# Gathered rows turned by VectorE instead of TensorE in the experts of a fused attention, mixture-of-experts and recurrence kernel

**Profiler page.** One profiled execution on the slowest core, in us unless ns is written; L12 is line 12 of the kernel. 1 busy time (PEld: TensorE's weight loads), 2 busy tenths in 40 slices (PEclk: granted clock), 3 DMA queues, 4 the chain that ended last, 5 costly groups with the idle time before them and its releaser, 6 DMA issues.

```text
span 1388.8 us, 36608 instructions
## 1 busy us (share of the span) xinstructions
PE 1349.2 (97%) x12548; PEld 1132.0 (82%) x12548; DVE 926.1 (67%) x2284; ACT 702.4 (51%) x1886; POOL 571.9 (41%) x1080
## 2 busy tenths in 40 slices
PE   7999999999999999999999999999999999999995
PEld 6888888787887878787878789877888888888885
DVE  4888888486245464545455543366888888888764
ACT  4666666313444434443444454344566666666653
POOL 3566565314111111111111010655777777777443
PEclk9999999999999999999999999999999999999998
DMA  5443444253111111111111112441121112111000
GB/s 160 120 119 115 117 130 131 73 177 128 42 43 39 50 43 43 43 50 43 39 46 43 38 45 93 148 150 58 46 64 48 59 59 71 48 53 54 10 9 31
DMA packets 106743, 99.88 MB, mean 72 GB/s; under 512 B 14208, under 2 KB 97920, under 8 KB 106560
## 3 DMA queue, kind: packets, MB, share of 16 engines
q1 hardware_dynamic: 98944, 78.92, 18.4%
q0 software_dynamic: 6240, 17.05, 4.3%
q10 hardware_dynamic: 1376, 1.57, 0.3%
HBM read 63.68 MB, written 33.82 MB: 70 GB/s over the span
## 4 chain that ended last, share of the span: by engine, by line
PE 91%; DVE 3%; issue 2%; ACT 2%; POOL 1%; DVEq 0%; DMA 0%; ACTq 0%; POOLq 0%
PE wa_P L1224 10%; PE wa_Y L1236 6%; PE wa_qv L1224 6%; PE wa_Z L1236 5%; PE wa_xk L1224 4%; PE la_E L1726 4%; PE la_G L1599 3%; PE wa_Y L459 2%; PE la_E L1841 2%; PE wa_xk L510 2%; PE wa_S L1120 2%; PE wa_S L446 2%; PE wa_qv L519 2%; PE la_E L1731 2%; PE wa_qv L522 2%; PE la_O L1599 2%
## 5 line engine op out<-in xcount | busy, mean ns | idle before, releaser
L1058 POOL DMA_INDIRECT slot_xa<-xn,source x60 | 61.5, 1024 | 444.1 <-PE wa_Z L1210 358.2
L1094 ACT COPY lane_w<-w 128x256 f32 x204 | 78.9, 387 | 55.5 <-issue 53.1
L1224 PE MATMUL wa_P<-ex_xT,lane_w 128*128 128x256 f32 (+1 forms) x476 | 98.1, 358 | 0.1
L1224 PEld LDWEIGHTS wa_P<-ex_xT,lane_w 128*128 128x128 f32 x476 | 80.4, 190 | 11.8 <-issue 3.2
L1094 DVE COPY lane_w<-w 128x256 f32 x204 | 58.4, 286 | 45.4 <-issue 37.6
L1893 DVE TENSOR_TENSOR la_em<-la_E,consts 128x512 f32<-128x512 f32 x128 | 79.1, 681 | 4.2 <-PE la_E L1841 3.9
L2203 POOL DMA_INDIRECT la_a<-yg,place x64 | 65.3, 1020 | 37.9 <-issue 14.4
L1418 POOL TENSOR_TENSOR la_ln_rs<-la_ln_ve,consts 128x1 f32<-128x1 f32 x128 | 74.3, 581 | 10.7
L1268 ACT COPY ex_yo<-wa_Y 128x256 f32<-128x256 f32 x34 | 12.7, 372 | 125.1 <-PE wa_Z L1236 107.3
L1111 DVE COPY stage<-w 128x768 f32 (+1 forms) x96 | 50.6, 527 | 28.2 <-issue 27.5
L1414 POOL TENSOR_SCALAR la_ln_ve<-la_ln_mv 128x1 f32<-128x1 f32 x128 | 29.5, 230 | 96.1 <-DVE la_ln_mv L1407 89.7
(11 more groups left out here) (369 smaller groups left out, 3938.0 us busy)
## 6 DMA issues: line engine op xcount, KB each, us to landing
w<-in_w SPq DMA_DIRECT2D x32, 320.0 KB, 3.7
yg<-ex_yo SPq DMA_DIRECT2D x26, 256.0 KB, 2.1
w<-in_w SPq DMA_DIRECT2D x16, 384.0 KB, 4.3
wa_xa<-in_x SPq DMA_DIRECT2D x32, 128.0 KB, 2.1
x<-wa_xo SPq DMA_DIRECT2D x32, 128.0 KB, 1.7
xn<-wa_xn SPq DMA_DIRECT2D x32, 128.0 KB, 1.9
xn1T<-wa_x1T SPq DMA_DIRECT2D x32, 128.0 KB, 2.1
tables<-ex_cs SPq DMA_DIRECT2D x16, 256.0 KB, 2.0
```

What stands on the lines that cost most here:

```text
L1058: e.indirect_dma_start(xa[q][:], None, xn1, bass.IndirectOffsetOnAxis(ap=source[:, i:i + 1], axis=0)).then_inc(S[f"xa{q}"], 16)
L1094: (e.tensor_copy(dst, src) if k else e.copy(dst, src)).then_inc(S[done], 1)
L1224: o = e.matmul(hb[m % len(hb)][:, x * w:(x + 1) * w], lanes[:, m % RING, k, x * P:(x + 1) * P], xT[n % 2][:, k, 0:w], start=(k == 0), stop ...
```

**Old kernel.**

| | before |
|---|---|
| median of 3 runs | 1389.19 us (1386.36 to 1390.15) |
| profiled execution | 1390.61 us, span 1388.8 us |
| granted TensorE clock | 0.993 of full speed |
| PE busy | 1349.2 us (97%) |
| PEld busy (weight loads) | 1132.0 us (82%) |
| DVE busy | 926.1 us (67%) |
| ACT busy | 702.4 us (51%) |
| POOL busy | 571.9 us (41%) |
| chain that ended last | PE 91%, DVE 3%, issue 2%, ACT 2%, POOL 1% |

**Reference program.**

```python
def _L0_ffn_ref(x, gate_w, w1, w2, w3, sw1, sw2, sw3):   # layer 2
    xt = x.reshape(-1, D)
    scores = jax.nn.softmax(xt @ gate_w.T, axis=-1)
    topk_w, topk_i = jax.lax.top_k(scores, 2)
    comb = jnp.zeros((T, 8)).at[jnp.arange(T)[:, None], topk_i].add(topk_w)
    y = jnp.zeros_like(xt)
    for e in range(8):                                    # hidden width 704
        y = y + comb[:, e:e + 1] * _swiglu(xt, w1[e], w2[e], w3[e])
    return y.reshape(B, S, D) + _swiglu(x, sw1, sw2, sw3)

x = x + _layernorm(_L0_attn_ref(_layernorm(x), ...))      # layer 1: attention in windows of 64
x = x + _layernorm(_L0_ffn_ref(_layernorm(x), ...))       # layer 2: experts
x = x + _layernorm(_L1_attn_ref(_layernorm(x), ...))      # layer 3: causal linear attention
x = x + _layernorm(_L1_ffn_ref(_layernorm(x), ...))       # layer 4: recurrence over 64 steps
```

**Patch.** The rows of a slot are gathered by quarters. The DRAM tensor of the normalised rows is read as rows of 64 floats, and four indirect DMAs bring a slot: the one of number a puts into partition 32b+i the quarter b of the token 32a+i. To that end the features of a row are stored in another order (`by_half`), and the index list `source` has four columns for a slot, made by 16 small matmuls (`spread`) on TensorE and one operation on VectorE. With this layout one 32x32-block transpose on VectorE for a slot (`turned`) gives `xT` in SBUF. The transposes on TensorE and the copies on ScalarE are gone. VectorE turns the rows of the next job behind unit 1, beside the output product. Four of the jobs of one slot come first, then the 26 pairs, then the other four. A gather waits until the last job that used its own buffer is turned; the gathers of a mixed slot come behind those of the job. The angle tables and a part of the fills of the mixed slots move to unit 1.

```diff
@@ -265,6 +266,7 @@
     bA, bB, bC, bR, pfx, ptot, psrc = bqv, bxk, bS[:, 0], bS[:, 1], bP[:, 0], bP[:, 1], bY
+    pspread = bY[:, P:P + SPLIT * SLOTS].rearrange("p (a n) -> p a n", a=SPLIT)
     with memory(nc, "sr") as (sb, ps):
...
@@ -315,6 +317,9 @@
         return b // 2 % 2 * 4 + b // 4 * 2 + b % 2
+    def by_half(xn):
+        return xn[:].rearrange("p (c k) -> p k c", k=KC)
...
@@ -428,6 +433,15 @@
+    def spread(e):
+        e.wait_ge(V["slot"], 1)
+        for a in range(SPLIT):
+            for b in range(SPLIT):
+                o = e.matmul(pspread[BLOCK * b:BLOCK * b + BLOCK, a], ident[:, BLOCK * a:BLOCK * a + BLOCK],
+                             slot_token[:], start=True, stop=True)
+        o.then_inc(V["spread"], 1)
     def tensor(e):
...
@@ -476,7 +490,7 @@
                 for k in range(KC):
-                    o = e.transpose(bP[:, 0, k * P:(k + 1) * P], B[i % 2]["xn1"][:, k * P:(k + 1) * P], ident)
+                    o = e.transpose(bP[:, 0, k * P:(k + 1) * P], by_half(B[i % 2]["xn1"])[:, k], ident)
                 o.then_inc(S["x1p"], 1)
...
@@ -550,6 +564,8 @@
         for q in range(EARLY, NG + 1):
+            if q == FIRST_HOT + 4:
+                spread(e)
             for g in tile(q, 0, NG):
...
@@ -564,7 +580,6 @@
                 e.wait_ge(V["src"], 1)
-                ex_tensor(e, "first")
             result(e, q - 1)
...
@@ -772,10 +787,12 @@
                 weigh()
+                e.wait_ge(V["mm"], G)
+                e.tensor_scalar(slot_token[:], psrc[:, 0:SLOTS], float(T // 2), None, ALU.add).then_inc(V["slot"], 1)
                 owners()
             if q == FIRST_HOT + 3:
-                e.wait_ge(V["mm"], G)
-                e.tensor_scalar(source[:], psrc[:, 0:SLOTS], float(T // 2), None, ALU.add).then_inc(V["src"], 1)
+                e.wait_ge(V["spread"], 1)
+                e.tensor_scalar(source[:], pspread, float(SPLIT), K["quarter"], ALU.mult, ALU.add).then_inc(V["src"], 1)
         e.wait_ge(V["src"], 1)
...
@@ -823,7 +840,8 @@
                     e.wait_ge(S[f"xno{i % 2}"], 16 * (i // 2))
-                norm_apply(e, S, "3", i, d["ln3"], XO[i % RO][:], d["xn1"][:])
+                norm_apply(e, S, "3", i, d["ln3"], chunks(XO[i % RO][:], KC),
+                           by_half(d["xn1"]))
             for i in tile(s, 3, NT):
...
@@ -1022,11 +1040,22 @@
+        LEAD = ONES // 2
+        ORDER = (*range(PAIRS, PAIRS + LEAD), *range(PAIRS), *range(PAIRS + LEAD, JOBS))
+        def is_pair(n):
+            return ORDER[n] < PAIRS
         def width(n):
-            return R if n < PAIRS else P
+            return R if is_pair(n) else P
         def slots_of(n):
-            return (2 * n, 2 * n + 1) if n < PAIRS else (PAIRS + n,)
+            return (2 * ORDER[n], 2 * ORDER[n] + 1) if is_pair(n) else (PAIRS + ORDER[n],)
+        def ticks_of(n):
+            first = sum(len(slots_of(j)) for j in range(n))
+            return tuple(range(first, first + len(slots_of(n))))
...
@@ -1043,27 +1072,45 @@
+        quarters = xn1.rearrange("t (b n) -> (t b) n", n=KC * BLOCK)
+        def gather(e, rows_in, slot, done):
+            for a in range(SPLIT):
+                e.indirect_dma_start(rows_in[:, a * KC * BLOCK:(a + 1) * KC * BLOCK], None, quarters,
+                                     bass.IndirectOffsetOnAxis(ap=source[:, a, slot:slot + 1], axis=0)).then_inc(done, 16)
+        def lane(n):
+            return (0, 1) if is_pair(n) else (n % 2,)
+        def uses(q, n):
+            return sum(q in lane(j) for j in range(n))
+        def last_use(q, n):
+            return max([j for j in range(n) if q in lane(j)], default=-1)
         def gpsimd(e, n0, n1):
             for n in range(n0, n1):
-                for i in slots_of(n):
-                    for m in mixed(i, 0):
+                for q, i in zip(lane(n), slots_of(n)):
+                    if last_use(q, n) >= 0:
+                        e.wait_ge(S["xT"], last_use(q, n) + 1)
+                    gather(e, xa[q], i, S[f"xa{q}"])
+                for h in ticks_of(n):
+                    for m in mixed(h, 0):
                         if m >= 1:
-                            e.wait_ge(S["mxTp"], m)
-                        e.indirect_dma_start(M["xa"], None, xn1, bass.IndirectOffsetOnAxis(
-                            ap=source[:, SLOTS + m:SLOTS + m + 1], axis=0)).then_inc(S["mxa"], 16)
-                if n >= 1:
-                    e.wait_ge(S["xTp"], n)
-                for q, i in enumerate(slots_of(n)):
-                    e.indirect_dma_start(xa[q][:], None, xn1, bass.IndirectOffsetOnAxis(
-                        ap=source[:, i:i + 1], axis=0)).then_inc(S[f"xa{q}"], 16)
+                            e.wait_ge(S["mxT"], m)
+                        gather(e, M["xa"], SLOTS + m, S["mxa"])
         def sync(e, n0, n1):
             for n in range(n0, n1):
                 i, q = slots_of(n)[0], width(n) // P
                 e.wait_ge(S["yo"], n + 1)
                 e.dma_start(yg[i * P:(i + q) * P, :].rearrange("(q p) c -> p q c", p=P), yo[:, 0:q]).then_inc(S["yst"], 16)
-                for h in slots_of(n):
+                for h in ticks_of(n):
                     for m in mixed(h, 5):
...
@@ -1123,17 +1170,12 @@
-            for m in mixed(h, 0):
-                e.wait_ge(S["mxa"], 16 * m + 16)
-                if m >= 1:
-                    e.wait_ge(S["myo"], m)
-                for k in range(KC):
-                    o = e.transpose(mb[1][:, k * P:(k + 1) * P], M["xa"][:, k * P:(k + 1) * P], K["ident"])
-                o.then_inc(S["mxTp"], 1)
             for m, n in fill_of(h):
                 e.wait_ge(S["mst"], len(FILLS) * m + n + 1)
                 if n == 0:
                     e.wait_ge(S["mxT"], m + 1)
+                    if m >= 1:
+                        e.wait_ge(S["myo"], m)
                 if n == 2:
...
@@ -1199,16 +1238,27 @@
+        def turned(e, dst, rows_in):
+            return e.transpose(dst.rearrange("p k (a i) -> p a k i", i=BLOCK),
+                               rows_in.rearrange("p (a i k) -> p a k i", k=KC, i=BLOCK))
         def rows_turned(e, n):
-            for q in range(width(n) // P):
-                e.wait_ge(S[f"xa{q}"], 16 * (n + 1))
+            for q in lane(n):
+                e.wait_ge(S[f"xa{q}"], 16 * SPLIT * uses(q, n + 1))
             if n >= 2:
-                e.wait_ge(S["yo"], n - 1)
-            for q in range(width(n) // P):
-                for k in range(KC):
-                    o = e.transpose(yb[q][:, C + k * P:C + (k + 1) * P], xa[q][:, k * P:(k + 1) * P], K["ident"])
-            o.then_inc(S["xTp"], 1)
+                e.wait_ge(S["h"], UNITS * (n - 1))
+            for x, q in enumerate(lane(n)):
+                o = turned(e, xT[n % 2][:, :, x * P:(x + 1) * P], xa[q][:])
+            o.then_inc(S["xT"], 1)
+        def mixed_turned(e, h):
+            for m in mixed(h, 0):
+                e.wait_ge(S["mxa"], 16 * SPLIT * (m + 1))
+                if m >= 1:
+                    e.wait_ge(S["mh1"], m)
+                turned(e, M["xT"], M["xa"]).then_inc(S["mxT"], 1)
...
@@ -1238,8 +1288,6 @@
         def tensor(e, part):
-            if part == "first":
-                rows_turned(e, 0)
             if part == "last":
...
@@ -1248,17 +1296,9 @@
                     if u == 2:
-                        mixed_products(e, slots_of(n)[0])
-                    if u == 3 and n + 1 < JOBS:
-                        rows_turned(e, n + 1)
-                    if u == UNITS - 1 and n < PAIRS:
-                        mixed_products(e, slots_of(n)[1])
-        def rows_copied(e, n):
-            e.wait_ge(S["xTp"], n + 1)
-            for q in range(width(n) // P):
-                o = e.copy(xT[n % 2][:, :, q * P:(q + 1) * P], chunks(yb[q][:, C:2 * C], KC))
-            o.then_inc(S["xT"], 1)
+                        mixed_products(e, ticks_of(n)[0])
+                    if u == UNITS - 1 and is_pair(n):
+                        mixed_products(e, ticks_of(n)[1])
...
@@ -1288,7 +1328,6 @@
                 later.wait(e)
-                rows_copied(e, 0)
                 for m in range(AHEAD):
...
@@ -1309,16 +1348,15 @@
                     fetch(e, m + AHEAD, 0, "wa")
+                    if u == 1:
+                        for h in ticks_of(n):
+                            tables_on_scalar(e, h)
                     if u == 1 and n >= 1:
                         result_copied(e, n - 1)
                     if u == 2:
-                        mixed_copies(e, slots_of(n)[0])
-                        tables_on_scalar(e, slots_of(n)[0])
-                    if u == 3 and n + 1 < JOBS:
-                        rows_copied(e, n + 1)
-                    if u == UNITS - 1 and n < PAIRS:
-                        mixed_copies(e, slots_of(n)[1])
-                        tables_on_scalar(e, slots_of(n)[1])
+                        mixed_copies(e, ticks_of(n)[0])
+                    if u == UNITS - 1 and is_pair(n):
```

(42 more changed lines are left out.)

**Forecast.** TensorE was taken as the bound, with VectorE's work free if in time. Gains of 14.3 and 2.2 us, less 1.5 and 0.5 us, gave 14.5 us, so 1374.7 us, between 1367 and 1384 us.

**Outcome.** New time over old: 1.0034, so close to no change.

The kernel after takes 1392.47 us (median of 8 runs, 1390.91 to 1397.68), the kernel before 1389.04 us (8 runs): a ratio of 1.0034, 95% interval 1.0018 to 1.0049. A gain of 14.5 us was forecast; the time rose by about 3.4 us.

A forecast was written before the change was run, and what follows sets the result against it.

The forecast's parts named there:

- the bound that gave GpSimd the room: Expert stage: eight gathers for a pair take 8.3 us, some 12 with a mixed slot, against about 16 us.
- The saving: Expert jobs: transposes removed from TensorE, 0.43 us for each of 26 pairs and 0.22 us for 14 slots, give 14.3 us.
- TensorE is busy 477 of 479 us: From 341 to 820 us TensorE is the bound, busy 477.25 of 479.00 us, so work leaving its order shortens the time.
- The waits of 1.21 and 1.04 us in the jobs of one slot: Idle where mixed-slot fills held VectorE up; fills now lie under the longer pairs, which gives back 2.2 us.
- the 2 us for the index list and the start: Added: 16 small matmuls, about 1.5 us, and about 0.5 us at the start, where first gathers wait for them.
- the bound of 1 us: VectorE: 66 block transposes, even at 1 us each, would bring it only to 311 of 479 us.
- the copies of ScalarE were off the path: Expert stage: the copies taken from ScalarE were not on the path; no gain was put in for them.
- The slower case that was named: Gathers or block transposes cost two to three times that; rows late some 1 us in 26 pairs: 1401 us; slower 0.07.
- the 16.5 us that were to be had: Expert stage: the forecast gains before costs, 14.3 us of transposes and 2.2 us of idle waits.

**Why the prediction was wrong.**

What was forecast: the transposes that leave TensorE give 14.3 us and two short waits 2.2 us, the index list and the start cost 2 us; VectorE and GpSimd have the room; 1374.7 us. Measured were 1392.47 us against 1389.04 us.

- The main cause of the outcome is the number of gather instructions, 264 in place of 66 in the expert stage. With one gather for each slot and all else as in the changed kernel it took 1379.5 us, 13.0 us less. With four gathers for each slot as the one change to the old kernel it took 1403.6 us, 14 us more, and 1402.1 us, 11 us more, when the four brought 32 rows each, so that the rows were no more than before. (Such differences compare medians of two series and are good to 1 or 2 us.)
- The step that failed was the bound that gave GpSimd the room: eight gathers for a pair at 1.04 us are 8.3 us, some 12 us with a mixed slot, against about 16 us of a pair job. In the steady stretch it holds: from 431 us on VectorE never waited for rows. But it was read from the steady stretch only. A gather comes every 1.25 us, with the 0.30 us of issue that the 1.04 us leave out, so a pair takes 10.0 us, and from one turn to the next 12.2 us pass; and at the start the jobs are the short ones of about 8 us. The first four pairs were turned 6.0, 4.3, 3.3 and 3.8 us late, GpSimd having begun the gathers of the first only at 365 us, behind 87 semaphore clears. VectorE works in order, so the gate product that TensorE needed stood behind the late turn. TensorE lost 3.5 us there, 0.9 us in the second pair, 3.0 us at the first mixed slot, and 1.7 us by a clock that fell to 0.79 of full speed behind the first wait. With the clears spread, and the first pair's gathers ahead of them, the kernel took 1389.3 us, 3.1 us less.
- A term was missing: GpSimd's drain at the program's end. It rose from 7.05 to 9.99 us, and nothing follows it, so all 2.9 us are in the time. A drain placed between the stages brought the last one to 6.05 us and the changed kernel to 1388.6 us, 3.9 us less.
- The saving was right as a time of TensorE and too large as a gain. The transposes take 0.43 us a pair and 0.22 us a slot, and TensorE is busy 13.4 us less. But in the six jobs that hold the first part of a mixed slot, 0.65 us of transposes stood in front of matmuls that wait for VectorE's copies anyway (a wait of 0.20 us once in the old kernel, 0.5 to 1.2 us six times with the transposes gone and few gathers, 5.0 us in all; VectorE reached the end of the copies 7.0 us behind the start of the unit in both, in the job compared). That TensorE is busy 477 of 479 us, as the forecast had it, does not say that each piece of it is on the path. With two of the four copies moved to unit 1 the changed kernel took 1387.8 us, 4.7 us less.
- The waits of 1.21 and 1.04 us in the jobs of one slot went, as forecast; but about 1.5 us came in the first leading job (0.67, 0.54 and 0.24 us), where VectorE has copies of weights between its gate products; that these are the cause is read from the timeline and was not tested. Without any leading jobs the kernel took 1391.2 us, so as they stand they gain nothing.
- Too large was the 2 us for the index list and the start: the 16 matmuls hold TensorE for 0.60 us, and the wait before the last unit of the shared expert grew by 0.44 us.
- Right: a block transpose of 128x256 takes 0.40 to 0.45 us on VectorE, under the bound of 1 us, and VectorE has the room; the copies of ScalarE were off the path. The Trainium skill, VectorE: DVE Perf Modes, "The three transpose paths", says that VectorE transposes blocks of 32x32 each for itself and not a whole 128x128 tile. The trace does not contradict it: one such transpose for a slot, 0.43 us, does all the turning once the rows come by quarters, and the quarters are what made the change dear.
- The slower case that was named, rows late by some 1 us in each of 26 pairs, since gathers or transposes cost two to three times as much, had the right mechanism in the wrong place, and for another reason than it named: four pairs were late, not 26, and one gather cost no more than before.
- The two profiles have nearly the same span (1388.8 and 1389.1 us), but that of the changed kernel is the fastest of its eight executions (1390.91 us), and it began the experts 1.4 us earlier, in part because the other had a clock of 0.83 from 10 to 20 us and it had 1.00. The medians are to be compared, not the spans.

The losses: 2.9 us of drain, 9.1 us at the first pairs and the first mixed slot (3.5 + 0.9 + 3.0 + 1.7), about 4 us of five fills and 1.5 us in the leading job make 17.5 us. With 1.0 us for the index list and the start, less the 16.5 us that were to be had, that is 2.0 us slower. The profiled execution was 1.9 us above the old kernel's median; the medians differ by 3.4 us, and the last 1.4 us are not accounted for.

With the clears spread, the first mixed slot's gathers earlier, the copies earlier and the drain in the middle the same idea gives 1380.2 us, ratio 0.9917 (0.9903 to 0.9931) to the old kernel: the gain was there, and was lost to the order of GpSimd and VectorE. Without the drain in the middle it is 1382.4 us, 0.9937. That drain could be had without the change too: in the old kernel it made the final drain 1.0 us shorter, and the time 1388.8 us, 0.9988 (0.9975 to 1.0002), which does not settle a gain.

**What to carry to other kernels.**

Count the instructions of a software-generated DMA and not only its bytes: each cost GpSimd 1.25 us of cadence with 128 rows and 1.17 us with 32, and some 15 ns of the final drain with either. A bound of the kind "it fits in a job" has to be worked out for the first and for the shortest jobs too, with their own lengths and with everything that the issuing engine does in between. Before work is counted as gain because its engine is full, look at what the next instruction on that engine waits for: work in front of a wait is free, and here some 4 of the 16.5 us were such work.

**What the runs showed of the hardware that was not expected.**

- GpSimd's drain: 6.06 us with 64 indirect gathers since the last drain, 6.88 and 7.05 us with 130, 9.99 us with 328, the same with quarter rows and with whole rows of a quarter of the slot. A drain placed where GpSimd waits anyway took 3.9 of the 9.99 us out of the end. In the middle, where the last gathers are recent, it lasted 6.6 us after 66 gathers and 8.9 to 11.7 us after 264; why it is longer there stays open.
- A gather of 32 rows takes 0.87 us of GpSimd, one of 128 rows 0.94 us, of 256-byte or of 1024-byte rows. The Trainium skill, DMA: Bandwidth & Descriptors, "Anatomy of one DMA — SWDGE (gpsimd) path", calls the generation of descriptors a small, variable part of a fixed cost of about 2 us; the rows agree that it hardly goes by the descriptors, but for GpSimd itself it is 0.9 us each time, which is what bounds here.
- Clearing 87 semaphores one by one takes GpSimd 6.4 us.
- The clock behind a wait of TensorE was not the same each time. 3.5 us of waiting were followed by a granted clock of 0.79 over 8 us, 1.7 us lost. A wait of 5.4 us (one leading job) and one of 2.4 us (clears spread and fills early) had 0.83 over the 10 us around their end, again 1.7 us, and one of 5.6 us (quarters in the old kernel) had 0.66. But behind waits of 3.6 us (drain in the middle) and 3.7 us (fills early) the clock stayed at 1.00 over the next 8 us, and the 1.7 us came later, behind a second wait of 2.5 and 2.4 us.
